# Edge sums of a graph layer: edge weights multiplied into the one-hot matrices on VectorE, ScalarE's pass over the gathered rows given up

## The chip, the cores and the metric

The kernel runs on one core of a Trainium2 chip. The metric is the time of one execution on the device in microseconds (us), median of several runs. The engines are PE (TensorE), DVE (VectorE), ACT (ScalarE), POOL (GpSimd) and SP (the queue of plain DMAs).

## The reference

A network of a graph layer, a mixture of experts, a second graph layer and an MLP, over 6250 nodes of 256 features and 100000 edges. The change touches the edge sums of the second graph layer, which runs twice:

```
def _hconv(x, src, dst, ew, w1, b1, w2, b2, g, b):
    h = relu(x @ w1 + b1)
    msg = ew[:, None] * h[src]
    agg = segment_sum(msg, dst, num_segments=x.shape[0])
    h = agg @ w2 + b2
    return relu(_bn(h, g, b))
...
dst = (6250 * uniform(100000) ** 2.0).astype(int32)   # sorted
```

Each edge takes row `h[src]`, scales it by the edge's weight and adds it to node `dst`. The edges come sorted by `dst`, densest at the low nodes.

## The kernel before

The program is a row of stages with a barrier of all engines between them. `segment_sum` is the stage of the edge sums; it is called twice. The list of edges is cut into tiles of 128 edges (one edge per partition); G = 4 tiles are a group, and there are NG = 196 groups, so 784 tiles per call. The rows of `h` lie in device memory (`h_rows`). Per group `g`, in slot `h` of a ring of RING = 7:

- ACT (`fetch`) copies the group's source, target and weight columns into the slot's `edge` (L771), and turns the source column into whole numbers in `idx` (L773). It does so for group g + 7 once DVE has set `slots_free` of the slot.
- POOL (L763) waits for `idx_ready` and issues four indirect DMAs, each gathering 128 rows of 256 f32 into `msg`. Nothing else runs on POOL in this stage.
- ACT (`scale`, L779) waits until the four gathers have landed and multiplies each of the four 128x256 tiles of `msg` in place with the weight of its edge; four ACTIVATE instructions per group. In ACT's order the scaling of the group three slots ahead (LEAD = 3) stands ahead of each wait for `slots_free`.
- DVE (`matrices`) builds four one-hot matrices of 128x128 in one instruction over 512 columns: entry (edge, n) is 1 where the edge's target is node n of the first node tile (L820, a tensor_tensor of `iota` and `edge`, both in SBUF). For a group whose targets reach into further node tiles there is one more set for each of these (L822, a scalar_tensor_tensor, two SBUF inputs too). The matrices of group g + 1 are built before the sum of group g is taken up.
- PE (`products`, L800) waits for `scaled` and for the matrices, and multiplies the rows with the matrices, four tiles added up in one bank, for both halves of the features: 8 matmuls in the code, 16 in the profile.
- DVE (`add`, L828) adds the bank into the sums in `T`, and then frees the slot.

At the start of each call DVE clears `T` (L839, 12800 columns).

The first graph layer's stage, `scattered_sum`, does similar work in another way. It has three lines that the prediction uses: L448, POOL's indirect scatter-add; L616, DVE's four tensor_scalar instructions per group (compare `iota` with a target, multiply with a weight, 128x128 each); and L630, a tensor_scalar on 128x4 that shifts the targets for a further node tile. L605 there is a scalar_tensor_tensor with two SBUF inputs.

Of the kernel before, what the change touches and what calls it, by code (L numbers as in the profile page):

```python
# [20 lines left out]
ALU = mybir.AluOpType  # L21
ACT = mybir.ActivationFunctionType
AX = mybir.AxisListType

P = 128
# [10 lines left out]
SRC, DST, WEIGHT = range(3)  # L36
EPT = 784
G = 4
NG = EPT // G
GE = G * P  # L40
GR = NG // 2
RING = 7
LEAD = 3
# [23 lines left out]
def take(eng, sem, n=1):  # L67

    eng.wait_ge(sem, n)
    eng.sem_inc(sem, -n)  # L70


def chain(eng, ins, sem):

    ins.then_inc(sem, 1)
    take(eng, sem)
# [6 lines left out]
def stage(nc, fn, name):  # L83

    with ExitStack() as ctx:
        tag, used = f"{name}{nc.next_id()}", []

        def sb(what, shape, dt=F32):
            return ctx.enter_context(nc.sbuf_tensor(f"{tag}_{what}", shape, dt))

        def sem(what):
            used.append(nc.alloc_semaphore(f"{tag}_{what}"))
            return used[-1]

        with nc.Block(no_gpsimd_drain=True) as block:
            fn(block, sb, sem)
        nc.clear_and_free_semaphores(used)
        nc.all_engine_barrier()


def flat(t):
    return t[:].rearrange("p a b -> p (a b)")


def carve(area, start, shape):

    size = int(np.prod(shape))
    v = area[:, start:start + size]
    if len(shape) == 2:
        v = v.rearrange("p (a b) -> p a b", b=shape[1])  # L110
    if len(shape) == 3:
        v = v.rearrange("p (a b c) -> p a b c", b=shape[1], c=shape[2])
    return v
# [182 lines left out]
def load_w(eng, c, slot, w_dram):  # L296

    eng.dma_start(c.w[slot][:], w_dram.rearrange("(k p) n -> p k n", p=P)).then_inc(c.w_in[slot], 16)
# [426 lines left out]
def segment_sum(nc, c, edges, take_from, add_to, ranges, next_slot, next_w):  # L725

    def run(block, sb, sem):
        free = flat(c.A)
        msg = carve(free, 0, (RING * G, D))
        hot = carve(free, RING * G * D, (3, G, P))
        idx, edge = sb("idx", [P, RING, G], I32), sb("edge", [P, RING, 3, G])
        acc = c.ps[0:3]  # L740
        rings = lambda name: [sem(f"{name}{h}") for h in range(RING)]
        copied, idx_ready, keys_ready = sem("copied"), rings("idx_ready"), rings("keys_ready")
        landed, scaled, slots_free = rings("landed"), rings("scaled"), rings("slots_free")
        hot_ready, summed = [sem(f"hot_ready{s}") for s in range(3)], [sem(f"summed{s}") for s in range(3)]
        v, zero = sem("v"), sem("zero")

        def node_tiles(eng, g):

            _, (lo, hi) = nc.values_load_multi_w_load_instructions(
                ranges[0:1, bass.ds(g * 2, 2)], engines=[eng], min_val=0, max_val=FULL + 1, skip_runtime_bounds_check_because=CLAMPED)  # L750
            return nc.s_assert_within(lo, 0, FULL, skip_runtime_bounds_check_because=CLAMPED), hi

        @block.sync
        def _(sp):
            load_w(sp, c, next_slot, next_w)

        @block.gpsimd
        def _(pool):
            with pool.Fori(0, NG // RING):
                for h in range(RING):  # L760
                    take(pool, idx_ready[h])
                    for j in range(G):
                        pool.indirect_dma_start(msg[:, h * G + j, :], None, c.h_dram,  # L763
                                                bass.IndirectOffsetOnAxis(ap=idx[:, h, j:j + 1], axis=0)
                                                ).then_inc(landed[h], 16)

        @block.scalar
        def _(act):
            def fetch(g, h):

                chain(act, act.copy(edge[:, h], edges[:, :, bass.ds(g * G, G)]), copied)  # L771
                act.sem_inc(keys_ready[h], 1)
                act.copy(idx[:, h, :], edge[:, h, take_from, :]).then_inc(idx_ready[h], 1)  # L773

            def scale(q, h):
                act.wait_ge(landed[h], q * (16 * G) + 16 * G)
                for j in range(G):
                    m = msg[:, h * G + j, :]
                    ins = act.activation(m, m, ACT.Identity, scale=edge[:, h, WEIGHT, j:j + 1])  # L779
                ins.then_inc(scaled[h], 1)  # L780

            for h in range(RING):
                fetch(h, h)
            for h in range(LEAD):
                scale(0, h)
            with act.Fori(0, NG // RING - 1) as q:
                for h in range(RING):
                    scale(q + (h + LEAD) // RING, (h + LEAD) % RING)
                    take(act, slots_free[h])
                    fetch((q + 1) * RING + h, h)  # L790
            for h in range(LEAD, RING):
                scale(NG // RING - 1, h)

        @block.tensor
        def _(pe):
            def products(h, s):
                take(pe, hot_ready[s])
                for k in range(KD):
                    for j in range(G):
                        mm = pe.matmul(acc[s][:, k * P:(k + 1) * P], msg[:, h * G + j, k * P:(k + 1) * P], hot[:, s, j, :],  # L800
                                       start=(j == 0), stop=(j == G - 1))
                mm.then_inc(summed[s], 1)

            with pe.Fori(0, NG // RING) as q:
                for h in range(RING):
                    take(pe, scaled[h])
                    products(h, h % 2)
                    lo, hi = node_tiles(mybir.EngineType.PE, q * RING + h)
                    with pe.If(lo + 1 < hi):
                        with pe.Fori(lo + 1, hi):  # L810
                            products(h, 2)

        @block.vector
        def _(dve):
            def matrices(h, skip, s):

                cols = c.iota[:][:, None, :].to_broadcast([P, G, P])
                keys = edge[:, h, add_to, :][:, :, None].to_broadcast([P, G, P])
                if skip is None:
                    ins = dve.tensor_tensor(hot[:, s], cols, keys, ALU.is_equal)  # L820
                else:
                    ins = dve.scalar_tensor_tensor(hot[:, s], cols, c.first[:, bass.ds(skip, 1)], keys, ALU.add, ALU.is_equal)  # L822
                ins.then_inc(hot_ready[s], 1)

            def add(b, s):
                take(dve, summed[s])
                cols = c.T[:, :, bass.ds(b * P, P)]
                chain(dve, dve.tensor_tensor(cols, cols, acc[s][:, 0:D].rearrange("p (k n) -> p k n", k=KD), ALU.add), v)  # L828

            def finish(h, lo, hi):  # L830
                with dve.If(lo + 1 < hi):
                    with dve.Fori(lo + 1, hi) as b:
                        skip = nc.s_assert_within(b - lo, 1, FULL, skip_runtime_bounds_check_because=CLAMPED)
                        matrices(h, skip, 2)
                        add(b, 2)
                add(lo, h % 2)
                dve.sem_inc(slots_free[h], 1)

            chain(dve, dve.memset(c.T[:], 0.0), zero)  # L839
            with dve.Fori(0, NG // RING) as q:  # L840
                last = None
                for h in range(RING):
                    take(dve, keys_ready[h])
                    matrices(h, None, h % 2)
                    if last:
                        finish(*last)
                    last = (h, *node_tiles(mybir.EngineType.DVE, q * RING + h))
                finish(*last)
    stage(nc, run, "segment_sum")


# [1632 lines left out]
```

## Time and profile before

| what | value |
|---|---|
| median of 3 runs | 5404.58 us (5401.44 to 5407.86) |
| the profiled execution's own time | 5406.27 us |
| its span in the trace | 5404.5 us |
| PE, DVE, ACT, POOL busy over the span | 70%, 37%, 36%, 57% |
| first call of `segment_sum` | about 2737 to 3757 us of the span |
| second call | about 3896 to 4916 us |

The two calls take some 2040 us together, 38% of the span. Busy shares over the whole span mix stages with different limits, so the stage is read by itself.

### The profile page before, as it was taken

Reading aid. Unit: us, or ns where it says so; the run is one execution under the profiler, and the core shown is the slowest. Engines: PE = TensorE matmul, PEld = TensorE weight load, DVE = VectorE, ACT = ScalarE, POOL = GpSimd, SP = SyncE. Lnnn points to the kernel's source line nnn. Section 1 sums busy time; section 2 is a strip of 40 time slices with the busy share of each in tenths; the row PEclk is TensorE's granted clock in tenths of the full one; section 3 lists DMA queues with packets and bytes.
Section 4 is the critical chain, followed back from the end, with each engine's and each line's share of the span. In section 5 each row is a group of like instructions: output and inputs, shape, how many; then the busy total and the mean of one; then the engine's idle time right before and its main releaser. Section 6 shows DMA issues by size and latency. Waiting matters only on the chain. (4 is left out here: it accounts for less than half of the span.)

```text
span 5404.5 us, 82603 instructions
## 1 busy us (share of the span) xinstructions
PE 3760.3 (70%) x19305; PEld 3196.3 (59%) x19306; DVE 2020.8 (37%) x5468; ACT 1957.6 (36%) x4823; POOL 3105.5 (57%) x2684
## 2 busy tenths in 40 slices
PE   3667666777667499999766666666555666665789
PEld 3555555555554488888655556666455655665567
DVE  6444444455546511111222222223422222234555
ACT  3223333332334222222343333333633333334543
POOL 5888888888840033333257777775177777772110
PEclk8777788888978799999877778888778788887899
DMA  7666666666670666666333333332233333331000
GB/s 247 88 88 88 88 88 87 88 88 88 88 184 31 167 184 184 184 185 186 118 104 102 103 101 101 102 101 76 67 103 103 101 102 101 101 101 34 24 18 23
DMA packets 373213, 569.87 MB, mean 105 GB/s; under 512 B 68039, under 2 KB 297099, under 8 KB 371188
## 3 DMA queue, kind: packets, MB, share of 16 engines
q0 software_dynamic: 210224, 344.84, 32.9%
q1 hardware_dynamic: 161652, 206.40, 12.1%
q10 hardware_dynamic: 1232, 17.43, 0.8%
q8 instruction: 42, 0.69, 0.1%
q14 instruction: 63, 0.52, 0.0%
HBM read 398.97 MB, written 169.49 MB: 105 GB/s over the span
## 5 line engine op out<-in xcount | busy, mean ns | idle before, releaser
L763 POOL DMA_INDIRECT A<-h_rows,segment_sum_idx x1568 | 1542.2, 984 | 699.3 <-issue 526.2
L800 PE MATMUL bank<-A 128*128 128x128 f32 x7808 | 1260.3, 333 | 785.4 <-PEq L70 784.7
L800 PEld LDWEIGHTS bank<-A 128*128 128x128 f32 x7808 | 1195.2, 244 | 850.9 <-issue 850.3
L448 POOL DMA_INDIRECT node_sums<-T,scattered_sum_idx x760 | 1179.8, 1552 | 240.0 <-issue 216.4
L779 ACT ACTIVATE A<-A,segment_sum_edge 128x256 f32<-128x256 f32 x1568 | 668.0, 496 | 1180.7 <-DMA A<-h_rows,segment_sum_idx 1180.7
L550 PE MATMUL bank<-X,T 128*128 x1952 | 629.8, 480 | 105.8 <-PEq L70 103.0
L828 DVE TENSOR_TENSOR T<-T,bank 128x256 f32 x488 | 205.2, 421 | 1104.2 <-DVEq L70 1104.0
L544 PE MATMUL bank<-T 128*128 128x128 f32 x1952 | 347.7, 334 | 380.0 <-PEq L70 379.8
L550 PEld LDWEIGHTS bank<-X,T 128*128 128x128 f32 x1952 | 460.9, 248 | 204.6 <-issue 127.8
L544 PEld LDWEIGHTS bank<-T 128*128 128x128 f32 x1952 | 306.9, 237 | 395.8 <-issue 391.5
L1641 POOL DMA_INDIRECT x_rows<-A,expert_ffn_ring_out x104 | 164.4, 1581 | 500.9 <-DMA x_rows<-A,expert_ffn_ring_out 255.5
L605 DVE SCALAR_TENSOR_TENSOR T<-T,edges,not_after 128x128 f32<-128x128 int16 x784 | 224.7, 349 | 541.3 <-DVEq L70 501.2
L820 DVE TENSOR_TENSOR A<-iota,segment_sum_edge 128x512 f32<-128x512 f32 x392 | 272.4, 695 | 342.7 <-DVEq L70 339.3
L1676 ACT ACTIVATE T<-bank,A 128x256 f32<-128x256 f32 x416 | 195.9, 474 | 463.1 <-ACTq L70 463.0
L492 ACT CAST scattered_sum_idx<-scattered_sum_goal 128x4 int32<-128x4 f32 x196 | 37.9, 193 | 668.3 <-ACTq L70 668.3
L475 ACT ACTIVATE T<-bank,rstd 128x512 f32<-128x512 f32 x244 | 167.7, 687 | 286.1 <-ACTq L70 286.1
L616 DVE TENSOR_SCALAR T<-iota,edges 128x128 f32<-128x128 f32 x784 | 229.5, 388 | 23.0 <-issue 5.7
L495 ACT ACTIVATE T<-bank 128x512 f32<-128x512 f32 x392 | 212.7, 594 | 36.3 <-ACTq L70 35.7
L1692 PE MATMUL bank<-A,T 128*128 128x256 f32 x832 | 196.4, 389 | 19.3 <-PEq L70 19.3
L924 PE MATMUL bank<-T,w 128*128 (+1 forms) x800 | 190.8, 395 | 13.8 <-PEq L70 13.6
L1692 PE MATMUL bank<-A 128*128 128x256 f32 x832 | 193.0, 386 | 0.0
L1692 PEld LDWEIGHTS bank<-A,T 128*128 128x128 f32 x832 | 147.3, 190 | 64.3 <-issue 41.1
(328 smaller groups left out, 4272.9 us busy)
## 6 DMA issues: line engine op xcount, KB each, us to landing
T<-in_L_ffn_W SPq DMA_DIRECT2D x52, 1024.0 KB
A<-in_L_ffn_W SPq DMA_DIRECT2D x52, 1024.0 KB
T<-src_lanes SPq DMA_DIRECT2D x196, 128.0 KB, 3.2
A<-h_rows,segment_sum_idx POOLq DMA_INDIRECT x1568
A<-node_sums SPq DMA_DIRECT2D x36, 512.0 KB, 6.4
node_sums<-A ACTq DMA_DIRECT2D x2, 6528.0 KB, 30.3
h_rows<-A SPq DMA_DIRECT2D x50, 256.0 KB, 2.1
node_sums<-T,scattered_sum_idx POOLq DMA_INDIRECT x784, 3.9
```

Source lines behind the costliest of these rows:

```text
L448: pool.indirect_dma_start(c.sum_dram[at % COPIES], bass.IndirectOffsetOnAxis(ap=idx[:, h % LR, j:j + 1], axis=0), msg[:, h % LR * G + j, : ...
L495: ins = act.activation(msg[:, r * G + q * 2:r * G + q * 2 + 2, :].rearrange("p j d -> p (j d)"), out[s][q][:], ACT.Copy)
L544: mm = pe.matmul(mix[s][:, j * P:(j + 1) * P], picks[s][:, j, :], same[h % LR][:, j, :], start=True, stop=True)
L550: mm = pe.matmul(out[s][j // 2][:, j % 2 * D:(j % 2 + 1) * D], coef[p][:, j * P:(j + 1) * P], tile_at(c.X, b), start=(first and j % 2 == 0 ...
L605: ins = dve.scalar_tensor_tensor(same[r][:, j, :], lane[:, j * P:(j + 1) * P], c.edges[:, SRC, bass.ds(g * G + j, 1)], c.not_after[:], ALU ...
L616: ins = ts(picks[s][:, j, :], c.iota[:], key(j), c.edges[:, WEIGHT, bass.ds(g * G + j, 1)], ALU.is_equal, ALU.mult)
L763: pool.indirect_dma_start(msg[:, h * G + j, :], None, c.h_dram, bass.IndirectOffsetOnAxis(ap=idx[:, h, j:j + 1], axis=0)).then_inc(landed[ ...
L779: ins = act.activation(m, m, ACT.Identity, scale=edge[:, h, WEIGHT, j:j + 1])
L800: mm = pe.matmul(acc[s][:, k * P:(k + 1) * P], msg[:, h * G + j, k * P:(k + 1) * P], hot[:, s, j, :], start=(j == 0), stop=(j == G - 1))
L820: ins = dve.tensor_tensor(hot[:, s], cols, keys, ALU.is_equal)
L828: chain(dve, dve.tensor_tensor(cols, cols, acc[s][:, 0:D].rearrange("p (k n) -> p k n", k=KD), ALU.add), v)
L1692: mm = pe.matmul(ph[k % 2][:, 0:TOK], w1[s][:, d, k * P:(k + 1) * P], xe[:, d, :], start=(d == 0), stop=(d == KD - 1))
```

## The change

In `segment_sum` ACT's `scale` and the semaphores `scaled` are gone. PE waits for the landing of the four gathers itself. DVE builds each group's four matrices with four tensor_scalar instructions of 128 columns, which compare with the target and multiply with the weight; a matrix entry is now the weight or 0. For a further node tile one tensor_scalar on 128x4 first subtracts the tile's first node from the targets, into the new tile `rest`, and DVE waits for it.

```
-            def scale(q, h):
-                act.wait_ge(landed[h], q * (16 * G) + 16 * G)
-                for j in range(G):
-                    m = msg[:, h * G + j, :]
-                    ins = act.activation(m, m, ACT.Identity, scale=edge[:, h, WEIGHT, j:j + 1])
-                ins.then_inc(scaled[h], 1)
...
             with act.Fori(0, NG // RING - 1) as q:
                 for h in range(RING):
-                    scale(q + (h + LEAD) // RING, (h + LEAD) % RING)
                     take(act, slots_free[h])
                     fetch((q + 1) * RING + h, h)
...
-                    take(pe, scaled[h])
+                    pe.wait_ge(landed[h], q * (16 * G) + 16 * G)
                     products(h, h % 2)
...
-                cols = c.iota[:][:, None, :].to_broadcast([P, G, P])
-                keys = edge[:, h, add_to, :][:, :, None].to_broadcast([P, G, P])
-                if skip is None:
-                    ins = dve.tensor_tensor(hot[:, s], cols, keys, ALU.is_equal)
-                else:
-                    ins = dve.scalar_tensor_tensor(hot[:, s], cols, c.first[:, bass.ds(skip, 1)], keys, ALU.add, ALU.is_equal)
+                keys = edge[:, h, add_to, :]
+                if skip is not None:
+                    chain(dve, dve.tensor_scalar(rest[:], keys, c.first[:, bass.ds(skip, 1)], None, ALU.subtract), v)
+                    keys = rest[:]
+                for j in range(G):
+                    ins = dve.tensor_scalar(hot[:, s, j, :], c.iota[:], keys[:, j:j + 1], edge[:, h, WEIGHT, j:j + 1],
+                                            ALU.is_equal, ALU.mult)
```

DVE's instructions at the start of a call, from the loop's head on to the first group's further node tile. `A` holds the matrices, `T` the sums; before:

```order
1119 L840 UNCONDITIONAL_BRANCH
1120 L820 TENSOR_TENSOR A<-iota,segment_sum_edge 128x512
1121 L749 ISA
1122 L749 TENSOR_LOAD dst_ranges
1123 L820 TENSOR_TENSOR A<-iota,segment_sum_edge 128x512
...
1128 L822 SCALAR_TENSOR_TENSOR A<-iota,first,segment_sum_edge 128x512
1129 L828 ISA
1130 L828 TENSOR_TENSOR T<-T,bank 128x2x128
```

The same place after:

```order
1119 L830 UNCONDITIONAL_BRANCH
1120 L811 TENSOR_SCALAR A<-iota,segment_sum_edge 128x128 x4
1121 L750 ISA
1122 L750 TENSOR_LOAD dst_ranges
1123 L811 TENSOR_SCALAR A<-iota,segment_sum_edge 128x128 x4
...
1128 L808 TENSOR_SCALAR segment_sum_rest<-segment_sum_edge,first 128x4
1129 L811 TENSOR_SCALAR A<-iota,segment_sum_rest,segment_sum_edge 128x128 x4
1130 L818 ISA
1131 L818 TENSOR_TENSOR T<-T,bank 128x2x128
```

Each instruction over 512 columns has become four over 128, at the same place in DVE's order; a further node tile has one small instruction more.

ACT's instructions at the head of its loop, before:

```order
665 L779 ACTIVATE A<-A,segment_sum_edge 128x256 x12
666 L786 UNCONDITIONAL_BRANCH
667 L786 ISA
668 L779 ACTIVATE A<-A,segment_sum_edge 128x256 x4
669 L771 ISA
670 L771 COPY segment_sum_edge<-edges 128x12
671 L773 CAST segment_sum_idx<-segment_sum_edge 128x4
672 L779 ACTIVATE A<-A,segment_sum_edge 128x256 x4
```

After:

```order
663 L772 COPY segment_sum_edge<-edges 128x12
664 L774 CAST segment_sum_idx<-segment_sum_edge 128x4
665 L778 UNCONDITIONAL_BRANCH
666 L772 ISA
667 L772 COPY segment_sum_edge<-edges 128x12
668 L774 CAST segment_sum_idx<-segment_sum_edge 128x4
669 L772 ISA
670 L772 COPY segment_sum_edge<-edges 128x12
```

The four scalings ahead of each fetch are gone, so a fetch no longer stands behind the landing of a later group.

## Rows read from the trace of the kernel before

**Rows 1.** The page's costliest groups: line, engine, names, count | busy us, mean ns | idle before.

```profile
L763 POOL DMA_INDIRECT A<-h_rows,segment_sum_idx x1568 | 1542.2, 984 | 699.3 <-issue 526.2
L448 POOL DMA_INDIRECT node_sums<-T,scattered_sum_idx x760 | 1179.8, 1552 | 240.0 <-issue 216.4
...
L779 ACT ACTIVATE A<-A,segment_sum_edge 128x256 f32<-128x256 f32 x1568 | 668.0, 496 | 1180.7 <-DMA A<-h_rows,segment_sum_idx 1180.7
```

**Rows 2.** Busy time of the engines in stretches of both calls, granted clock, DMA share.

```profile
core 0: us, PE busy (x) PEld busy (x) DVE busy (x) ACT busy (x) POOL busy (x), PEclk, DMA share, GB/s
2740.00:3740.00 1000.00, 627.05 (x3840) 594.91 (x3840) 275.92 (x483) 383.53 (x1154) 763.66 (x777) 0.79 0.35 102
3900.00:4900.00 1000.00, 614.40 (x3840) 582.27 (x3840) 274.97 (x482) 383.24 (x1152) 763.73 (x776) 0.81 0.35 102
```

**Rows 3.** Line L763, the gathers: durations min/median/max in ns, and idle time before.

```profile
L763 POOL DMA_INDIRECT A<-h_rows,segment_sum_idx x1568: 942/946/1474, 2738.4 to 4906.6; - x196
...
  issue: 526.2, 1236
  POOLq L70: 172.3, 329
  ACT segment_sum_idx L773: 0.9, 3
```

**Rows 4.** POOL at the start of the first call, in order of time: start, us, engine.

```profile
2746.03 0.94 POOL L763 DMA_INDIRECT A<-h_rows,segment_sum_idx  x1 [0.30 <-POOLq L70]
...
2749.78 0.95 POOL L763 DMA_INDIRECT A<-h_rows,segment_sum_idx  x1 [0.30 <-issue]
2751.03 1.23 POOL L763 DMA_INDIRECT A<-h_rows,segment_sum_idx  x1 [0.30 <-issue]
2752.56 0.95 POOL L763 DMA_INDIRECT A<-h_rows,segment_sum_idx  x1 [0.30 <-issue]
```

**Rows 5.** DVE at the same time.

```profile
2739.61 10.72 DVE L839 MEMSET T<- 128x12800 f32 x1 [25.02 <-issue]
2750.74 0.69 DVE L820 TENSOR_TENSOR A<-iota,segment_sum_edge 128x512 f32<-128x512 f32 x1 [0.41 <-DVEq L70]
2751.94 0.69 DVE L820 TENSOR_TENSOR A<-iota,segment_sum_edge 128x512 f32<-128x512 f32 x1 [0.50 <-DVEq L70]
```

**Rows 6.** Lines L820, L822 and L828, DVE's work per group: durations.

```profile
L820 DVE TENSOR_TENSOR A<-iota,segment_sum_edge x392: 691/693/767, 2750.7 to 4910.4; 128x512 f32<-128x512 f32 x196
...
L822 DVE SCALAR_TENSOR_TENSOR A<-iota,first,segment_sum_edge x96: 740/746/796, 2890.0 to 4901.0; 128x512 f32<-128x512 f32 x96
...
L828 DVE TENSOR_TENSOR T<-T,bank x488: 406/421/423, 2755.6 to 4914.3; 128x256 f32 x163
```

**Rows 7.** The end of the second call, in order of time.

```profile
4906.61 0.95 POOL L763 DMA_INDIRECT A<-h_rows,segment_sum_idx  x1 [0.30 <-issue]
...
4910.07 1.71 ACT L779 ACTIVATE A<-A,segment_sum_edge 128x256 f32<-128x256 f32 x4 [3.99 <-DMA A<-h_rows,segment_sum_idx]
...
4912.07 2.02 PE L800 MATMUL bank<-A 128*128 128x128 f32 x16 [2.52 <-PEq L70]
4914.33 0.42 DVE L828 TENSOR_TENSOR T<-T,bank 128x256 f32 x1 [2.93 <-DVEq L70]
```

**Rows 8.** Lines L448, L616 and L630 of the first graph layer: durations.

```profile
L448 POOL DMA_INDIRECT node_sums<-T,scattered_sum_idx x760: 1542/1547/1882, 134.8 to 1552.7; - x190
...
L616 DVE TENSOR_SCALAR T<-iota,edges x784: 327/345/678, 62.4 to 1517.2; 128x128 f32<-128x128 f32 x196
...
L616 DVE TENSOR_SCALAR T<-iota,scattered_sum_rest,edges x192: 327/344/677, 278.2 to 1512.1; 128x128 f32<-128x128 f32 x192
...
L630 DVE TENSOR_SCALAR scattered_sum_rest<-edges,first x48: 228/230/532, 277.6 to 1510.5; 128x4 f32 x44, 128x4 f32<-128x4 f32 x4
```

**Rows 9.** DVE and POOL near 1000 us, in order of time.

```profile
1000.02 1.54 POOL L448 DMA_INDIRECT node_sums<-T,scattered_sum_idx  x1 [0.30 <-issue]
1000.12 1.12 DVE L616 TENSOR_SCALAR T<-iota,edges 128x128 f32<-128x128 f32 x4
1001.71 0.23 DVE L630 TENSOR_SCALAR scattered_sum_rest<-edges,first 128x4 f32 x1 [0.48 <-issue]
1001.86 1.57 POOL L448 DMA_INDIRECT node_sums<-T,scattered_sum_idx  x1 [0.30 <-issue]
1002.24 1.11 DVE L616 TENSOR_SCALAR T<-iota,scattered_sum_rest,edges 128x128 f32<-128x128 f32 x4 [0.29 <-DVEq L70]
1003.80 1.55 POOL L448 DMA_INDIRECT node_sums<-T,scattered_sum_idx  x1 [0.37 <-issue]
```

More of the change, by code:

```diff
@@ L738, in run @@
         hot = carve(free, RING * G * D, (3, G, P))
+        rest = sb("rest", [P, G])
         idx, edge = sb("idx", [P, RING, G], I32), sb("edge", [P, RING, 3, G])
@@ L742, in run @@
         copied, idx_ready, keys_ready = sem("copied"), rings("idx_ready"), rings("keys_ready")
-        landed, scaled, slots_free = rings("landed"), rings("scaled"), rings("slots_free")
+        landed, slots_free = rings("landed"), rings("slots_free")
         hot_ready, summed = [sem(f"hot_ready{s}") for s in range(3)], [sem(f"summed{s}") for s in range(3)]
@@ L773, in fetch @@
                 act.copy(idx[:, h, :], edge[:, h, take_from, :]).then_inc(idx_ready[h], 1)
-            def scale(q, h):
-                act.wait_ge(landed[h], q * (16 * G) + 16 * G)
-                for j in range(G):
-                    m = msg[:, h * G + j, :]
-                    ins = act.activation(m, m, ACT.Identity, scale=edge[:, h, WEIGHT, j:j + 1])
-                ins.then_inc(scaled[h], 1)
             for h in range(RING):
                 fetch(h, h)
-            for h in range(LEAD):
-                scale(0, h)
             with act.Fori(0, NG // RING - 1) as q:
                 for h in range(RING):
-                    scale(q + (h + LEAD) // RING, (h + LEAD) % RING)
                     take(act, slots_free[h])
                     fetch((q + 1) * RING + h, h)
-            for h in range(LEAD, RING):
-                scale(NG // RING - 1, h)
         @block.tensor
```

## Prediction, made before the run

> **What bounds the kernel now.** First I read the stretches of the two calls in the table of windows [rows 2]: in 1000 us PE is busy for 627, ACT for 384, DVE for 276, POOL for 764, and the DMA engines at a share of 0.35. No engine looks full. The view of the gathers' line tells more [rows 3]: all idle time ahead of POOL's 1568 gathers is "issue" or POOL's own queue, and only 0.9 us, three times, is a wait for an index from ACT. In order of time [rows 4] each gather starts 0.30 us after the one ahead of it ended. So POOL runs without a stop: 0.946 + 0.305 us a gather where nothing disturbs it, four to a group. POOL issues as fast as it can, and the others wait for landings: ACT's scaling waited 1180.7 us for them over the two calls [rows 1]. The length of a call is 784 gathers at POOL's pace, plus what follows the last landing.
>
> The second thing to see is that the gathers aren't all alike. The median is 946 ns, the mean 984, the longest 1474 [rows 1, 3]. Set DVE beside POOL [rows 4, 5]. The gather at 2751.03 took 1.23 us; L820 was under way from 2750.74 to 2751.43, that is until 0.40 us after that gather's start, and the gather is 0.28 longer than undisturbed. The gather at 2752.56 has an L820 that ends 0.07 us after its start, and took 0.95. So a gather that starts while a DVE instruction with two SBUF inputs runs stands still, from some 0.12 us after its start until that instruction ends. The bank-reading L828 [rows 6] is no such case: it has one SBUF input. The price over both calls is 1542.2 - 1568 x 0.946 = 58.9 us [rows 1, 3], all on the path. Over 392 + 96 sets of matrices [rows 6] that is 0.12 us each.
>
> **The change part by part.**
>
> *ACT's scaling goes* (1568 instructions, 668 us busy [rows 1]). Beside the gathers it costs nothing: the next gathers hide it. At a call's end nothing does: the last group has landed at 4910.07, PE starts at 4912.07 [rows 7]. PE now waits for the landing itself, so 2.0 us go per call, the four ACTIVATEs and the handover: -4.0 us. The last matrices stand ready by then, since DVE builds them before the sum of the group ahead. What is late next there is the landing itself, 2.5 us after the last gather instruction's end [rows 7], which stays.
>
> *ACT's fetches* no longer stand behind the landing of a later group. POOL waited 0.9 us for an index [rows 3], so at most that is gained: 0.
>
> *L820 and L822 go*: with them the 58.9 us on POOL.
>
> *Four tensor_scalars come per set*, 4 x 488 = 1952 of them, with one SBUF tensor input. The stage has none, but the first graph layer has the same instruction beside POOL's scatter-adds: 976 of L616, in runs of four that last 1.11 to 1.12 us [rows 9]. DVE's own time isn't the bound: a set goes from 0.69 to some 1.12 us, 0.42 more, which for 244 sets per call is about 100 us on 276 busy in 1000; a further tile has also the small tensor_scalar (0.23) and its wait (0.29) [rows 9], for 48 sets a call. DVE's and PE's work is hidden under POOL's 5.0 us a group; a group with one set needs 1.12 + 0.42 on DVE and one pass of 2.0 us on PE [rows 7]. If that cover failed, a further tile would cost its own chain, about 0.5 + 1.1 + 2.0 + 0.4 = 4.0 us, 96 times; the seven slots of the ring stand between that and POOL.
>
> What they do to POOL is the open term. A scatter-add at 1000.02 with a whole run of L616 on top of it took 1.54 us, its undisturbed length; the next ones with L630 and L616 in them 1.57 and 1.55 [rows 8, 9]. It is the tensor_scalar that waits: its longest is 678 ns against a median of 345 [rows 8]. The bound from above: charge all that L448's mean has over its shortest, 1552 - 1542 = 10 ns on 760, so 7.6 us, to the 976 tensor_scalars [rows 1, 8]. That makes 7.8 ns each, and 1952 would cost 15 us. From below it is 0. I take 5 us, since that stage also has two-input instructions (L605) which must carry part of the 7.6. A second hint is the 10.72 us memset, with one access to SBUF: gathers within it took 0.94 to 0.95 [rows 4, 5], so even a long DVE instruction doesn't hold POOL as such.
>
> *The clock.* POOL's pace doesn't depend on PE's. The granted clock in the calls is 0.79 and 0.81 [rows 2]; the products run in the shadow of the gathers at either. What a shifted clock does to the stages behind them I leave at 0, with 4 us either way in the range.
>
> The sum: -58.9 - 4.0 + 5 = -57.9 us, on the profiled execution's 5406.3 us; that is 1.7 us over the median of the runs, so the median goes from 5404.6 to 5346.7.
>
> **A rule against the change.** The trace shows runs of the one-input tensor_scalar under POOL's indirect DMAs without a cost to POOL, and instructions with two SBUF inputs that hold it until they end [rows 4, 5, 9]. The Trainium skill, "SBUF — State Buffer", section "Who interferes with whom", says of the second what the rows show, that such an instruction contends with a POOL instruction that reads SBUF. Of the first it says the reverse of what I forecast: an f32 tensor_scalar from SBUF to SBUF can take a two-port mode, takes the pair shared with GpSimd for its whole instruction, and then POOL cannot write the descriptors of its DMAs. By that, the change swaps one block for a longer one; the first rival below works that out from rows.
>
> **The rivals.**
>
> *1. The runs of tensor_scalars hold POOL to their end (slower).* Mechanism: the four follow each other without a gap in which POOL gets in, and a gather that starts within a run waits for its end, as it did for L820. Such a wait grows with the square of the run's length, since both the chance to be hit and the mean wait grow with it: 58.9 x (1.12 / 0.70)^2 = 151 us, with 0.70 the mean of L820 and L822. The change would cost 151 - 58.9 - 4.0 = +88 us: 5493. It decides for slower once a run costs POOL 0.13 us, (58.9 + 4.0) / 488. For it: the rule above. Against it: 1.54 us under a full run [rows 9], and 10 ns at most over 760 scatter-adds. But the gathers, at 946 ns, are another instruction than the scatter-adds, and neither stands beside a tensor_scalar in this trace. 6 in 100.
>
> *2. The runs fall in step with the gathers (smaller gain).* DVE's runs are started by landings, so they stand at a nearly fixed place in POOL's period. If that place is one where a tensor_scalar of 345 ns does hold a gather, each set costs more than the mean of the other stage: up to some 60 ns, 488 times, 29 us. The gain is 58.9 + 4.0 - 29 = 34 us: 5371. For it: the maximum of L448 (1882) [rows 8] shows that some are held. Against: PE's passes vary with the clock, which moves the place. 14 in 100.
>
> *3. The gathers' pace isn't POOL's to set (no change).* If the DMA engines or their rings gave the pace, shorter POOL instructions would turn into waits between them. Then only the 4 us at the ends come: 5401. Against: the DMA share is 0.35 and all gaps are 0.30 us [rows 2, 4]. 3 in 100.
>
> **How the numbers follow.** Forecast, 77 in 100: 5346.7, between 5337 (no cost of the new instructions, clock -4) and 5361 (15 us for them, clock +4). Rival 2 has 14, about 5361 to 5385; rival 3 has 3, rival 1 has 6. The range for 8 in 10 takes in the forecast's own and the nearer half of rival 2: 5336 to 5374. A measurement of this kernel tells about 0.2% (11 us) from no change. Faster by more: 77 + 14 = 91 in 100; within: 3; slower: 6.
>
> **What would show it.** In the profile after: the mean of the gathers' line at 946 to 956 ns, from 984, with no value near 1.4 us; the gaps between them still 0.30 us; a call's stretch from its first to its last gather about 27 us shorter; PE's last pass of a call starting within 0.4 us of the landing. The tensor_scalars should show a median near 345 ns and a tail over 600 ns: it is they that wait. A mean of the gathers over 1000 ns would mean rival 1; a mean of 946 with larger gaps would mean rival 3. Waits of POOL for the index would mean that DVE's longer chain in groups with further tiles isn't covered by the ring.

## The result, and the profile after

The changed kernel takes 5352.1 us (median of 6 runs, 5350.1 to 5356.0), against 5403.0 us for the kernel before (6 runs, 5397.8 to 5409.1). The ratio is 0.9906, with an interval of 0.9893 to 0.9919: 51 us faster, between 44 and 58. The forecast was 5346.7 us, 58 us faster, with a range of 5336 to 5374.

The costliest groups on the page of the changed kernel, in the columns of [rows 1]:

```profile
L764 POOL DMA_INDIRECT A<-h_rows,segment_sum_idx x1568 | 1491.2, 951 | 698.9 <-issue 518.5
...
L448 POOL DMA_INDIRECT node_sums<-T,scattered_sum_idx x760 | 1179.6, 1552 | 236.8 <-issue 221.8
...
L811 DVE TENSOR_SCALAR A<-iota,segment_sum_edge 128x128 f32<-128x128 f32 x1568 | 438.5, 361 | 333.3 <-DVEq L70 333.3
```

The gathers' line went from 1542.2 to 1491.2 us, 51.0 less; its mean went from 984 to 951 ns, and the idle time before them did not change (699.3 and 698.9). The line by itself, as [rows 3], and then DVE's new lines, as [rows 6] and [rows 8]:

```profile
L764 POOL DMA_INDIRECT A<-h_rows,segment_sum_idx x1568: 940/946/1081, 2734.4 to 4851.6; - x196
...
  issue: 518.5, 1211
  POOLq L70: 180.4, 357
```

```profile
L811 DVE TENSOR_SCALAR A<-iota,segment_sum_edge x1568: 326/343/582, 2746.8 to 4858.3; 128x128 f32<-128x128 f32 x196
...
L808 DVE TENSOR_SCALAR segment_sum_rest<-segment_sum_edge,first x96: 209/225/450, 2882.3 to 4851.3; 128x4 f32<-128x4 f32 x96
```

The longest gather is 1081 ns (the very first, with nothing on DVE beside it; it took 1.08 us before as well), no longer 1474; the next longest is 1069. POOL's first and last gathers of the two calls give the balance of the span, here in order of time after the change:

```profile
2734.40 1.08 POOL L764 DMA_INDIRECT A<-h_rows,segment_sum_idx  x1 [72.04 <-POOLq L70]
...
3717.44 0.94 POOL L764 DMA_INDIRECT A<-h_rows,segment_sum_idx  x1 [0.30 <-issue]
...
3868.31 0.94 POOL L764 DMA_INDIRECT A<-h_rows,segment_sum_idx  x1 [149.92 <-issue]
...
4851.57 0.95 POOL L764 DMA_INDIRECT A<-h_rows,segment_sum_idx  x1 [0.30 <-issue]
```

and the same places before:

```profile
2738.37 1.08 POOL L763 DMA_INDIRECT A<-h_rows,segment_sum_idx  x1 [72.37 <-POOLq L70]
...
3746.70 0.95 POOL L763 DMA_INDIRECT A<-h_rows,segment_sum_idx  x1 [0.30 <-issue]
...
3897.65 0.94 POOL L763 DMA_INDIRECT A<-h_rows,segment_sum_idx  x1 [150.00 <-issue]
```

From its first to its last gather a call took 1009.3 and 1009.9 us, and takes 984.0 and 984.2: 51.0 us less. From the last gather of the first call to the first of the second there lie 150.0 us before and 149.9 after; from the last gather of all to the end of the span 497.0 and 497.3. So the ends of the calls gained nothing in this pair of profiles. That 0 is uncertain by some 3 us an end: another profile of the changed kernel (the last experiment) has 152.7 and 500.8 us at the two places. The rest of the 54.7 us between the two spans is 4.0 us ahead of the first call, in stages the change does not touch; among the other runs that point lay at 2734.8 to 2741.3 us, so it is scatter from run to run.

### The profile page after: what moved, and what is told of

The parts are those of the page before. It is cut to its first block and busy times, and to the rows that moved or that the text cites. A ratio compares the mean times of both kernels' runs of the same rounds, so it can differ in the third digit from the quotient of the medians.

```text
span 5349.8 us, 82245 instructions
## 1 busy us (share of the span) xinstructions
PE 3710.9 (69%) x19305; PEld 3152.6 (59%) x19306; DVE 2248.2 (42%) x7028; ACT 1331.0 (25%) x3255; POOL 3053.9 (57%) x2684
## 5 line engine op out<-in xcount | busy, mean ns | idle before, releaser
L764 POOL DMA_INDIRECT A<-h_rows,segment_sum_idx x1568 | 1491.2, 951 | 698.9 <-issue 518.5
L789 PE MATMUL bank<-A 128*128 128x128 f32 x7808 | 1230.0, 328 | 768.7 <-PEq L70 664.9
L789 PEld LDWEIGHTS bank<-A 128*128 128x128 f32 x7808 | 1164.8, 239 | 834.2 <-issue 833.9
L448 POOL DMA_INDIRECT node_sums<-T,scattered_sum_idx x760 | 1179.6, 1552 | 236.8 <-issue 221.8
L550 PE MATMUL bank<-X,T 128*128 x1952 | 615.5, 472 | 95.9 <-PEq L70 92.4
L811 DVE TENSOR_SCALAR A<-iota,segment_sum_edge 128x128 f32<-128x128 f32 x1568 | 438.5, 361 | 333.3 <-DVEq L70 333.3
L772 ACT COPY segment_sum_edge<-edges 128x12 f32 (+1 forms) x392 | 78.6, 200 | 1706.6 <-ACTq L70 1699.8
L616 DVE TENSOR_SCALAR T<-iota,edges 128x128 f32<-128x128 f32 x784 | 233.1, 397 | 23.0 <-issue 5.7
```

The costliest lines, as they stand in the source:

```text
L448: pool.indirect_dma_start(c.sum_dram[at % COPIES], bass.IndirectOffsetOnAxis(ap=idx[:, h % LR, j:j + 1], axis=0), msg[:, h % LR * G + j, : ...
L550: mm = pe.matmul(out[s][j // 2][:, j % 2 * D:(j % 2 + 1) * D], coef[p][:, j * P:(j + 1) * P], tile_at(c.X, b), start=(first and j % 2 == 0 ...
L616: ins = ts(picks[s][:, j, :], c.iota[:], key(j), c.edges[:, WEIGHT, bass.ds(g * G + j, 1)], ALU.is_equal, ALU.mult)
L811: ins = dve.tensor_scalar(hot[:, s, j, :], c.iota[:], keys[:, j:j + 1], edge[:, h, WEIGHT, j:j + 1], ALU.is_equal, ALU.mult)
```

## The experiments

Ten kernels ran. The **holds** below are the gathers' busy time over 1568 x 0.946 = 1483.3 us: 58.9 us before, 7.9 after. Times are medians, and the ratio is to the kernel before on the same chip, which took 5404.6 us beside the first four, 5405.2 beside the next four and 5398.6 beside the last two.

### The matrices alone, and the scaling alone

The first keeps ACT's `scale` and `scaled` and builds the matrices in four one-input instructions. They compare only, so a run of four lasts 0.90 to 0.94 us, where the changed kernel's lasts 1.11:

```
-                    ins = dve.tensor_tensor(hot[:, s], cols, keys, ALU.is_equal)
+                for j in range(G):
+                    ins = dve.tensor_scalar(hot[:, s, j, :], c.iota[:], keys[:, j:j + 1], None, ALU.is_equal)
```

> ACT scales the gathered rows as before, and only DVE's matrices are built in the new way, four one-input tensor_scalars of 128 columns (comparison alone). Theory (a gather is held by a DVE instruction with two SBUF inputs, and hardly by one with one): the gathers' mean goes from 984 to about 951 ns, the gaps stay 0.30 us, and the time is that of the changed kernel within 5 us, 5350 to 5357. Rival (ACT's reading and writing of the gathered rows beside the gathers is what lengthened them): mean stays at 984, time 5398 to 5408.

Measured: 5355.2 us, ratio 0.9906 (0.9889 to 0.9922); gathers' mean 949 ns, holds 5.4 us. So the new matrices alone bring the whole gain, with ACT's scaling still there.

The second takes the changed kernel and puts L820 and L822 back in it, so ACT's scaling is all that is missing.

> ACT's scaling is gone and PE waits for the landing, but DVE builds the matrices as before with two-input instructions over 512 columns; the edge weights are left out of the sums. Theory: the gathers' mean stays at 984 ns and only the ends of the two calls can gain, up to 2 us each: 5399 to 5404. Rival (ACT lengthened the gathers): mean about 950 ns, 5348 to 5356.

Measured: 5384.3 us, ratio 0.9958 (0.9942 to 0.9975), 20 us faster; mean 972 ns, holds 41.0 us. That is neither of the two. 18 of the 20 us are holds that went with DVE's instructions unchanged. Either ACT's traffic in the gathered rows had a part in them after all, or the instants at which DVE works had moved to where fewer gathers start. To tell these apart, the next one keeps the four scalings in their place and with their duration, but on other rows:

```
-                    m = msg[:, h * G + j, :]
-                    ins = act.activation(m, m, ACT.Identity, scale=edge[:, h, WEIGHT, j:j + 1])
+                    ins = act.activation(spare[:, (h * G + j) % (4 * G), :], tile_at(c.X, h * G + j), ACT.Identity, scale=edge[:, h, WEIGHT, j:j + 1])
```

> The kernel before, with ACT's four scalings per group kept in place and time, but reading other rows that lie still and writing to a spare area; the gathered rows go into the product unscaled, so the weights are left out. Asks why taking the scaling away alone gave 20 us. Theory (the scaling only moves the instants of DVE's instructions against POOL's, ACT itself does not touch POOL): the order and delays are those of the kernel before, so holds of 50 to 65 us and 5396 to 5410. Rival (ACT's traffic in the gathered rows lengthens the gathers): holds stay at 41 us, 5384.

Measured: 5404.3 us, ratio 0.9998 (0.9988 to 1.0008); mean 984 ns, holds 60.0 us. So ACT's accesses to the gathered rows don't matter. What remains is the delay that the scaling puts between a landing and PE's pass, and so between POOL's clockwork and DVE's. The gathers themselves say the same: 229 of them are longer than 0.96 us before and 222 in this run, but 163 with the scaling gone, and those last 0.26 us too long on average in all three. So fewer gathers are hit, and each is hit as hard. The holds depend on this phase by a third of their size.

### How many inputs, or how long

The kernel before, with four two-input instructions of 128 columns in place of one of 512:

```
+                for j in range(G):
+                    key = edge[:, h, add_to, j:j + 1].to_broadcast([P, P])
+                    ins = dve.tensor_tensor(hot[:, s, j, :], c.iota[:], key, ALU.is_equal)
```

> The kernel before, with each set of matrices built by four two-input instructions of 128 columns instead of one of 512. Theory (two inputs hold POOL until the instruction ends, and POOL gets in between two of them): each instruction lasts about 0.26 us, a hold grows with the square of the length, so 58.9 x 4 x (0.26/0.70)^2 = 33 us of holds are left, gathers' mean 967 ns, time about 5377. If POOL does not get in between: 58.9 x (1.05/0.70)^2 = 132 us, mean 1030 ns, time about 5476. Rival (short instructions are what helped, whatever their inputs): holds of under 10 us, mean 951 ns, time about 5353.

Measured: 5360.9 us, ratio 0.9915 (0.9899 to 0.9932); mean 954 ns, holds 13.2 us. Short two-input instructions give 44 of the 51 us. My expectation of 33 us scaled the holds with the spacing of 0.26 us between instructions, as if a hold shrank only in that proportion; the longest gather shows how long it can be at most, 1091 - 946 = 145 ns:

```profile
L763 POOL DMA_INDIRECT A<-h_rows,segment_sum_idx x1568: 942/946/1091, 2738.5 to 4860.7; - x196
```

The reverse, a single one-input instruction over 512 columns in the changed kernel:

```
-                for j in range(G):
-                    ins = dve.tensor_scalar(hot[:, s, j, :], c.iota[:], keys[:, j:j + 1], edge[:, h, WEIGHT, j:j + 1],
+                ins = dve.tensor_scalar(hot[:, s], cols, keys[:, 0:1], edge[:, h, WEIGHT, 0:1],
                                             ALU.is_equal, ALU.mult)
```

> The changed kernel, with each set of matrices written by a single one-input tensor_scalar over 512 columns, which takes the key and the weight of the group's first tile for all four; so the sums of the other three tiles are wrong weights at wrong places. Theory (one input does not hold POOL to its end): gathers' mean 946 to 952 ns, time 5343 to 5353, and the long values are on the tensor_scalar. Rival (the length of an instruction counts, not its inputs): mean between 970 and 984 ns, time 5380 to 5400.

Measured: 5363.3 us, ratio 0.9919 (0.9902 to 0.9935); mean 958 ns, holds 18.3 us, longest gather 1233 ns. My theory (946 to 952 ns) fell: one input holds POOL too. Its trace in order of time:

```profile
2782.73 0.55 DVE L811 TENSOR_SCALAR A<-iota,segment_sum_edge 128x512 f32<-128x512 f32 x1 [0.41 <-DVEq L70]
2782.91 1.18 POOL L764 DMA_INDIRECT A<-h_rows,segment_sum_idx  x1 [0.30 <-issue]
...
2784.40 0.94 POOL L764 DMA_INDIRECT A<-h_rows,segment_sum_idx  x1 [0.30 <-issue]
```

The instruction ends at 2783.28, 0.36 to 0.37 us after the gather's start, and the gather is 0.24 longer than 0.946. That is what [rows 4, 5] show for two inputs, 0.40 and 0.28: in both the hold is the time to the instruction's end less 0.12 us. This fits, within 0.015 us, all 223 gathers of the kernel before that started under L820 or L822 and were held by more than 0.02 us, and 94 of the 95 such gathers here that started under a one-input instruction; the longest of these 95 is 1215 ns, a hold of 0.27 us.

There is a second, smaller kind of hold in this trace. Where L811 started 0.30 to 0.41 us after a gather did and so ran until after +0.84, that gather is too long as well, as if it needed something again at +0.83: 53 gathers, by 2.6 us in all, 0.02 to 0.13 each. The kernel before has none of this kind. (The 1233 ns gather is a single one of neither kind, with an L811 of 0.69 us that started 0.49 after it.)

The number of inputs does count for the size. The run with the scaling gone alone has 512 columns with two inputs and 41.0 us of holds; here it is 512 columns with one input and 18.3. The one-input instruction is shorter (0.55 us against 0.69). It also has to be further ahead to hold a gather: in this trace every L811 that held a gather in the first way had started at least 0.15 us before the gather, and those that started less than that ahead of it took up to 0.60 us themselves and held nothing. With two inputs in the trace of before 0.05 us ahead was enough.

The changed kernel has the hold too, with less to wait for:

```profile
2801.35 1.11 DVE L811 TENSOR_SCALAR A<-iota,segment_sum_edge 128x128 f32<-128x128 f32 x4 [1.03 <-DVEq L70]
...
2802.22 1.06 POOL L764 DMA_INDIRECT A<-h_rows,segment_sum_idx  x1 [0.30 <-issue]
```

The run ends at 2802.46, 0.24 after the gather's start, and the gather is 0.11 longer. That is the last instruction of its run. Where the gather started under one of the first three, it can't have waited for the run's end: after the first gather of all, none is longer than 1069 ns, a hold of 0.12 us.

### What the holds grow with

If a gather waits for the end of the one instruction under way, n instructions with a longest hold of L cost n x L^2 / (2 x 1.25 us), where 1.25 us is the distance of two gathers and the phase is taken as even. A middle length, two instructions of 256 columns in the kernel before, as a test:

> The kernel before, with each set of matrices built by two two-input instructions of 256 columns. Theory: the longest hold falls from 0.52 by the 0.27 us that 256 columns take, to 0.26 to 0.28; 976 x 0.27^2 / 2.5 = 28 us of holds, gathers' mean 964 ns, time about 5372, between one instruction of 512 (5404) and four of 128 (5361). Rival (the holds follow the busy time of DVE with two inputs, and the four short ones were a special case): about 59 us, 5404.

Measured: 5377.3 us, ratio 0.9948 (0.9931 to 0.9964); mean 965 ns, holds 29.2 us, longest gather 1203 ns. The formula's 28 us is near this one, and the rival's 59 us is ruled out. For the other runs of single instructions it is rougher: with the longest holds of their traces it gives 54 us for the 58.9 before, 16 for the 13.2 of four two-input instructions, 12 for the 7.9 of the changed kernel and 14 for the 15.5 of the first kind with one input and 512 columns. So it is an estimate that is good to about a half.

The pair of 512 columns, two instructions back to back where there was one:

```
+                    dve.tensor_tensor(spare[:, s], cols, keys, ALU.is_equal)
                     ins = dve.tensor_tensor(hot[:, s], cols, keys, ALU.is_equal)
```

> The kernel before, with each two-input instruction over 512 columns that builds the first tile's matrices done twice, back to back, the first into a spare area. Theory (a hold lasts to the end of the one instruction under way): with L = 0.52 for these and 0.57 us for those of further tiles, (784 x 0.52^2 + 96 x 0.57^2) / 2.5 = 97 us of holds: gathers' mean 1008 ns, time about 5441. Rival (the pair holds POOL as one run of 1.3 us): (392 x 1.13^2 + 96 x 0.57^2) / 2.5 = 213 us, mean 1082 ns, time about 5557.

Measured: 5422.0 us, ratio 1.0031 (1.0018 to 1.0043); mean 992 ns, holds 72.7 us, longest gather 1471 ns. The longest is no longer than the 1474 of [rows 3]. POOL gets in between the two; a pair does not hold as one run. The 97 us that the formula gives are too many, by an error of the size that the phase made above.

The same doubling in the changed kernel, eight one-input instructions per set:

> The changed kernel, with each run of four one-input tensor_scalars preceded by four more of the same that write to a spare area. New theory, after the first four runs: a gather waits at 0.12 us after its start for the end of the one DVE instruction under way, of either kind, and not for the run; so the holds are n x L^2 / (2 x 1.25) with L the longest hold of one instruction. Twice as many instructions of the same L give twice the holds of the changed kernel, 16 us instead of 7.9: gathers' mean 956 ns, time 5352 + 8 = 5360. Rival (a run holds as a whole once it is long): twice the run, four times the holds, 32 us: time 5376.

Measured: 5647.6 us, ratio 1.0450 (1.0433 to 1.0468). Both expectations missed it by over 270 us, and it is not the holds. Its row of the page:

```profile
L765 POOL DMA_INDIRECT A<-h_rows,segment_sum_idx x1568 | 1497.6, 955 | 953.0 <-issue 577.8
```

The mean is 955 ns, holds of 14.3 us, near twice the 7.9. But the idle time before the gathers rose from 698.9 to 953.0 us. In order of time, near the end of the first call:

```profile
3603.12 0.42 DVE L822 TENSOR_TENSOR T<-T,bank 128x256 f32 x1 [0.51 <-DVEq L70]
3603.89 0.20 ACT L773 COPY segment_sum_edge<-edges 128x12 f32 x1 [9.87 <-ACTq L70]
3604.27 0.19 ACT L775 CAST segment_sum_idx<-segment_sum_edge 128x4 int32<-128x4 f32 x1 [0.18 <-ACTq L70]
...
3605.29 0.96 POOL L765 DMA_INDIRECT A<-h_rows,segment_sum_idx  x1 [5.73 <-POOLq L70]
```

DVE adds and frees a slot, ACT fetches the index, and POOL, idle for 5.73 us, goes on. The seven slots are used up: with 1.03 us more per set, the chain of DVE and PE has become the bound. A call went from 984 us to 1098 and 1100, and what follows each call's last gather is longer by 30 us as well. The changed kernel never gets there, since all its gaps are 0.30 us, but the cover of its DVE work is thinner than one more run of four.

### The ends of the calls

At the end of the second call of the changed kernel, in order of time (DVE and PE):

```profile
4856.08 0.42 DVE L818 TENSOR_TENSOR T<-T,bank 128x256 f32 x1 [0.50 <-DVEq L70]
4857.54 1.11 DVE L811 TENSOR_SCALAR A<-iota,segment_sum_edge 128x128 f32<-128x128 f32 x4 [1.04 <-DVEq L70]
...
4858.75 2.02 PE L789 MATMUL bank<-A 128*128 128x128 f32 x16 [2.05 <-issue]
4861.02 0.42 DVE L818 TENSOR_TENSOR T<-T,bank 128x256 f32 x1 [2.04 <-DVEq L70]
```

The last gather ends at 4852.52, and +5.0 below means 5.0 us after such an end. Before, the landing came at +2.5 [rows 7]; here the last matrices begin at +5.0 and PE's last pass at +6.2, in the first call at +7.3, where it was +4.5 before. PE waits for DVE, not for the landing. In the run with the scaling gone alone, where the matrices are ready in time, the last pass starts at +2.6 in both calls:

```profile
4888.54 0.95 POOL L764 DMA_INDIRECT A<-h_rows,segment_sum_idx  x1 [0.30 <-issue]
...
4890.44 0.69 DVE L809 TENSOR_TENSOR A<-iota,segment_sum_edge 128x512 f32<-128x512 f32 x1 [1.03 <-DVEq L70]
...
4892.05 2.02 PE L789 MATMUL bank<-A 128*128 128x128 f32 x16 [2.44 <-PEq L70]
```

One reason for the lag is in the code: at the end of each lap of the ring, DVE takes up the last slot's sums before it builds the next matrices. A version that builds them first there too, with a buffer and a bank of its own for the seventh slot:

```
+            def first_tile(h):
+                take(dve, keys_ready[h])
+                matrices(h, None, bank(h))
+            first_tile(0)
+            with dve.Fori(0, NG // RING - 1) as q:
+                for h in range(RING):
+                    first_tile((h + 1) % RING)
+                    finish(h, *node_tiles(mybir.EngineType.DVE, q * RING + h))
...
```

> The changed kernel with DVE's look-ahead kept over the end of the ring: matrices of group g + 1 are built before the sums of group g also where g is the last of a lap (a third buffer and bank for the seventh slot). Asks why the ends of the calls gained nothing. Theory (the chain of DVE and PE runs behind the landings by the end of a call, the last matrices are ready 7.2 and 6.1 us after the last gather's end where the landing is at 2.5): with the look-ahead kept, the last matrices are ready before the landing or within 2 us of it, the last pass starts 2.6 to 5 us after the last gather, and 2 to 8 us go in all: 5344 to 5350, faster than both kernels. The gathers' mean stays at 950 ns. Rival (the end is set by the clock or the barrier): last pass no earlier or no gain in time, 5352.

> The changed kernel again, on the same chip as the run beside it, for the comparison of the two: 5350 to 5355, gathers' mean 951 ns.

Measured: 5349.0 us, ratio 0.9908 (0.9893 to 0.9923), and for the changed kernel beside it 5353.9, ratio 0.9916 (0.9903 to 0.9930). The last gathers and PE's last pass of its second call:

```profile
4853.70 0.94 POOL L765 DMA_INDIRECT A<-h_rows,segment_sum_idx  x1 [0.30 <-issue]
4853.90 1.11 DVE L812 TENSOR_SCALAR A<-iota,segment_sum_edge 128x128 f32<-128x128 f32 x4 [0.35 <-DVEq L70]
...
4857.20 3.43 PE L790 MATMUL bank<-A 128*128 128x128 f32 x16 [3.45 <-PEq L70]
...
4863.02 3.27 PE L919 MATMUL bank<-T,w 128*128 x8 [2.39 <-PEq L70]
```

The last pass now starts 2.6 us after the last gather's end (2.5 in the first call), where it was 7.3 and 10.0 in the run beside it. So the lag comes from DVE's order at the end of a lap. The gain in time is 4.9 us by the medians, but the intervals overlap, and it is not shown. Part of what the earlier pass wins is lost again: after an idle time of 3.45 us this pass took 3.43 at a granted clock of 0.56, where the late one of the changed kernel took 2.02 at 1.00.

The same trade stands between the kernel before and the changed one. The stretches around the end of the first call, first before (last gather to the next stage's first matmul, then the 10 us behind it), then after:

```profile
3747.60:3757.40 9.80, 3.55 (x24) 3.10 (x22) 1.52 (x3) 1.70 (x4) 0.05 (x1) 0.79 0.08 20
3757.40:3767.40 10.00, 9.95 (x32) 8.13 (x33) 1.54 (x5) 2.52 (x6) 0.00 (x0) 0.70 0.00 0
```

```profile
3718.40:3730.30 11.90, 5.86 (x49) 5.55 (x49) 3.83 (x12) 0.00 (x0) 0.00 (x0) 1.00 0.06 14
3730.30:3740.30 10.00, 10.00 (x46) 8.52 (x47) 3.02 (x8) 4.19 (x10) 0.00 (x0) 1.00 0.00 0
```

The granted clock is 0.79 and 0.70 before, 1.00 and 1.00 after: the next stage starts 2.1 us later after the last gather, does 46 matmuls in its first 10 us where it did 32, and reaches the next call at the same distance. From the next stage's first matmul to the next call's first gather it took 140.2 us before and 138.0 after. The other profile of the changed kernel, with its last pass at +10.0, has 138.1, and the kernel with the look-ahead kept, with its last pass at +2.5, has 140.0. So a late last pass goes with a faster stage behind it. That the clock is what gave the 2.1 us back is read from these rows; no run held it fixed.

## Why the prediction was right, and where it was not

**The bound.** Right. POOL's gathers set a call's length, all their gaps inside a call stayed 0.30 us, and what the gathers' line lost (51.0 us) is what the calls lost (51.0) and what the medians show (50.9). Each call is 25.3 and 25.7 us shorter, where 27 were named, and the difference is what the new instructions cost over the 5 us named.

**The 58.9 us of holds go.** Right as a sum. The reason was half right. A gather waits for a DVE instruction under way, but that it takes two inputs for this was wrong: with the inputs kept and the instruction cut in four, 45.7 of the 58.9 us went. The step from there to the changed kernel, with one input and the scaling gone, is 13.2 to 7.9, some 5 us. So the gain came mostly from the length of the instructions, which the prediction weighed only in its first rival.

**The new instructions cost 5 us, between 0 and 15.** They cost 7.9. The bounds came from the same instruction in the first graph layer; the 5 between them was a pick, so that it came near is in part luck. The sentence behind it, "it is the tensor_scalar that waits", told half: it does (582 ns at the longest, where a tail over 600 was named), but a gather waits for it as well, as the single instruction of 512 columns shows. The trace of before had this already: the 82 scatter-adds that started under an L616 are 1.2 us too long in all, one of them by 0.10 us. The memset was a poor hint: it holds no gather, but it reads nothing from SBUF, which the tensor_scalar does. Whether that makes the difference is not tested.

**The 4.0 us at the ends.** This is the step that failed: 0 came. "The last matrices stand ready by then" was taken from the order of the code and not from the trace, which has in the kernel before, beside the landing at 4910.07:

```profile
4910.38 0.69 DVE L820 TENSOR_TENSOR A<-iota,segment_sum_edge 128x512 f32<-128x512 f32 x1 [1.03 <-DVEq L70]
```

Those matrices end 1.0 us after the landing. With the scaling gone alone this lateness goes too (L809 ends at 4891.13, the last pass starts at 4892.05, +2.6), so the forecast's early pass does come with the old matrices. What the prediction put at nothing is the longer sets, 1.11 us in place of 0.69, in DVE's chain at the end of a lap: with them PE's last pass starts at +6.2 and +7.3, which is 3.7 and 4.8 us after the landing's +2.5 and not within 0.4 us of it, and with the look-ahead kept over the lap it starts at +2.6 and +2.5. That the later pass cost no time is put down above to the clock of the next stage, which is read and not tested, and the measured 0 is uncertain by some 3 us an end. Of the 7.0 us between forecast and result in the sum (57.9 and 50.9) this is 4.0 and the holds are 2.9.

**The cover of DVE's added time.** It held for POOL within the calls, but not at their ends. The double run shows that it was a risk: the prediction named it in a clause and gave it no chance, and 1.03 us more per set cost 295 us there.

**The first rival, and the rule.** The gathers' mean of 951 ns rules out that a run holds to its end, and the pair of long instructions shows the same: POOL gets in between two. But within one instruction the trace agrees with the Trainium skill, "SBUF — State Buffer", section "Who interferes with whom": a one-input f32 tensor_scalar blocks POOL's DMA instruction until it ends, just as a two-input instruction does (1.18 us against 0.94, above). I read the rule as speaking against the change; in fact it allows the gain, since what it makes POOL wait for is one instruction, and the change made that one short. In the weighing of this rival the words "neither stands beside a tensor_scalar in this trace" are wrong for the scatter-adds, which stand beside L616 in [rows 9].

**The second rival** (phase) is real in the kernel with the scaling gone alone, where it moved the holds from 58.9 to 41.0 us. In the changed kernel it has little left to act on. **The third** is ruled out: shorter gathers made shorter calls.

## What to carry to other kernels

Where POOL issues indirect DMAs back to back and sets the pace, look at the spread of their durations and not at their count: the time over the undisturbed length was here, but for the first gather, time in which a DVE instruction was in the way. The length of DVE's single instructions counted, roughly with its square, and not DVE's busy time: DVE worked 42% of the span instead of 37% and the kernel got faster. Before an added wait or a longer helper is called covered, find the last instant in the trace at which it is needed, and count how much slack the ring has left.

## What was not expected of the hardware

- One-input tensor_scalars over SBUF hold a gather to their end as two-input instructions do: 1215 ns at the longest of these holds for 512 columns, 0.55 us long. An instruction of 256 columns with two inputs gave 1203, of 512 columns 1474. The one-input ones had to start 0.15 us ahead of the gather to hold it, the two-input ones of 512 columns 0.05.
- The sum that reads a bank and one SBUF tensor (L828) and the memset of 10.72 us hold no gather: in the trace of before, 422 gathers that overlap L828 and no other work of DVE on tiles took 942 to 958 ns, and the 18 that overlap the two memsets 942 to 974.
- The holds are not independent of the phase: with the same DVE instructions they were 58.9, 60.0 and 41.0 us, the last with PE's passes starting some 2 us sooner after the landings.
